# A two-layer transformer kernel on one core: first head loaded alone, shifts made inside the blend, norms in halves, expert products padded to 128 rows

### Which function is being tuned?

```python
def _layernorm(x, axis=-1, eps=1e-05):
    m = jnp.mean(x, axis=axis, keepdims=True)
    v = jnp.var(x, axis=axis, keepdims=True)
    return (x - m) / jnp.sqrt(v + eps)

def _mlp(h, wg, wu, wd):                       # F = 176, 16 experts + 1 shared
    return jax.nn.silu(h @ wg) * (h @ wu) @ wd

def _adaptive_sparse_attn(xn, w_qkv, alpha_head, w_out):
    ...
    attn = jnp.einsum('bhqd,bhkd->bhqk', q, k) / math.sqrt(DK)
    dense = jnp.einsum('bhqk,bhkd->bhqd', jax.nn.softmax(attn, axis=-1), v)
    _, idx = jax.lax.top_k(attn, TOPK)
    ...
    attn_sp = jnp.where(keep, attn, jnp.float32(-1000000000.0))
    sparse = jnp.einsum('bhqk,bhkd->bhqd', jax.nn.softmax(attn_sp, axis=-1), v)
    gate = jax.nn.sigmoid(alpha_head)[None, :, None, None]
    out = gate * dense + (1.0 - gate) * sparse
```

### Which lines change?

Five edits in one. `norm_tokens` takes statistics, the power and the scaling in two halves of eight tiles. The experts' buffers are made ahead of the router, which loads them in four groups (12 transfers, not 51) and clears their padding on GpSimd; the down product's second part, its activations, the spread weights and the selector have 128 rows. In a unit TensorE waits once for `h_ready`, after two of the next unit's three products, then spreads the next weight. The search loads head 0 alone and clears only its upper rows by memset; the other heads' upper rows are copied by DMA from head 0's. `shift_rows` moves into `blend_heads`, beside the loads of the first head's stacks; clears go to GpSimd, in part.

```diff
@@ norm_tokens
+            half = NT // 2
+            for s in range(2):
+                tiles = range(s * half, (s + 1) * half)
+                for i in tiles:
+                    dve.bn_stats(stats[:, i], src[:, i]).then_inc(st, 1)
...
+                dve.tensor_scalar(var[:, hs], mv[:, hs, 1], LN_EPS, None, ALU.add).then_inc(mv_ready, 1)
             for i in range(NT):
+                if i % half == 0:
+                    dve.wait_ge(rstd_ready, i // half + 1)
...
+            for s in range(2):
+                hs = slice(s * (NT // 2), (s + 1) * (NT // 2))
+                pool.wait_ge(mv_ready, s + 1)
+                pool.tensor_tensor(rstd[:, hs], var[:, hs], c["powm"][:, hs], ALU.pow).then_inc(rstd_ready, 1)
@@ expert_buffers (new, called by route_top2)
+        "sel_ready": sem("e_sel"), "gu": sb("e_gu", [P, N, F0W]), "d0": sb("e_da", [P, N, D]), "d1": sb("e_db", [P, N, D]),
+        "w_t": sb("e_wt", [P, T], BF16), "sel": sb("e_sel", [P, E0, P], BF16), "pick": sb("e_pick", [3 * E0, E0]),
+        "h1": [sb(f"e_h1{b}", [P, BLK]) for b in range(2)]}
@@ route_top2
+            sp.wait_ge(w0["cleared"], 1)
+            for g, (first, last) in enumerate(((E0, E0 + 1), (0, 2), (2, 8), (8, E0))):
...
+                    sp.dma_start(buf[:, ns], ap[key][first:last].rearrange("e p f -> p e f")).then_inc(w0["loaded"][g], 16)
@@ experts0, TensorE
-                pe.matmul(spread_bank, sel[:, n - 1], w_t[:, b * BLK:(b + 1) * BLK], start=True, stop=True
+                pe.matmul(spread_bank, sel[0:P, n - 1], w_t[0:P, b * BLK:(b + 1) * BLK], start=True, stop=True
...
-                pe.matmul(out_bank, wd1[:, n], h1[k % 2][:], start=False, stop=(n == N - 1), skip_group_check=True
+                pe.matmul(out_bank, wd1[0:P, n], h1[k % 2][0:P], start=False, stop=(n == N - 1), skip_group_check=True
...
             for k in range(NB * N):
-                if k + 1 < NB * N:
-                    up(k + 1)
...
+                if more:
+                    up(k + 1, 0)
+                    up(k + 1, 1)
+                if turn:
+                    turn_out(k // N - 1)
+                pe.wait_ge(h_ready, k + 1)
+                if more and not turn:
+                    spread_weight(k + 1)
+                if more:
+                    up(k + 1, 2)
+                down(k)
+                if turn:
+                    spread_weight(k + 1)
@@ find_thresholds
+    HEADS = (slice(0, 1), slice(1, 4), slice(4, 8), slice(8, 12), slice(12, 16))
...
+            for g, hs in enumerate(HEADS):
+                if g:
+                    for st in (qs, ks):
+                        sp.dma_start(st[KROWS:P, hs], st[KROWS:P, 0:1].to_broadcast([P - KROWS, hs.stop - hs.start, T])
+                                     ).then_inc(loads[g], 16)
...
+                if g == 0:
+                    sp.wait_ge(loads[0], LOADED[0])
...
-                dve.memset(qs[64:P, 4 * g:4 * g + 4].rearrange("p h t -> p (h t)").bitcast(F32), 0.0).then_inc(q_cleared, 1)
+            dve.memset(qs[64:P, 0].bitcast(F32), 0.0).then_inc(q_cleared, 1)
...
-                pool.memset(ks[64:P, 4 * g:4 * g + 4].rearrange("p h t -> p (h t)").bitcast(F32), 0.0).then_inc(k_cleared, 1)
+            pool.memset(ks[64:P, 0].bitcast(F32), 0.0).then_inc(k_cleared, 1)
@@ blend_heads
+            sp.wait_ge(first_cleared, 2)
+            load_parts(0, 0)
+            for n in range(3):
+                sp.wait_ge(split, n + 1)
+                for k in range(2):
+                    sp.dma_start(shifts[k][n].rearrange("(g p) t -> p g t", g=2), third[n][:, 2 * k:2 * k + 2]
+                                 ).then_inc(stored, 16)
+            sp.wait_ge(stored, 96)
+            load_shifts(0, 0)
...
+            pool.memset(k_th[0][64:P].bitcast(F32), 0.0).then_inc(cleared, 1)
...
-            for t in k_m + k_th + q:
-                dve.memset(t[64:P].bitcast(F32), 0.0).then_inc(zeroed, 1)
...
+            dve.tensor_tensor(thr[:], thr[:], mx_all[:], ALU.min).then_inc(step, 1)
+            dve.memset(k_m[0][64:P].bitcast(F32), 0.0).then_inc(first_cleared, 1)
+            dve.memset(q[0][64:P].bitcast(F32), 0.0).then_inc(first_cleared, 1)
+            dve.wait_ge(taken, 1)
```

More of the change, by code:

```diff
@@ L154, in _ @@
         def _(dve):
-            for i in range(NT):
[L156 to L163, removed]
+            half = NT // 2
[3 more added lines that the diff above has]
+                    dve.bn_stats(stats[:, i], src[:, i]).then_inc(st, 1)
+                for i in tiles:
+                    dve.wait_ge(st, s * NT + i - s * half + 1)
+                    dve.bn_aggr(mv[:, i], stats[:, i]).then_inc(st, 1)
+                dve.wait_ge(st, (s + 1) * NT)
+                hs = slice(s * half, (s + 1) * half)
+                dve.tensor_scalar(var[:, hs], mv[:, hs, 1], LN_EPS, None, ALU.add).then_inc(mv_ready, 1)
+            for i in range(NT):
+                if i % half == 0:
+                    dve.wait_ge(rstd_ready, i // half + 1)
                 dve.tensor_scalar(dst[:, i], src[:, i], mv[:, i, 0:1], rstd[:, i:i + 1],
@@ L631, in _, with expert_buffers, sb @@
             take_y(NT - 1, 1)
+def expert_buffers(nc, c, sem):
+    N = E0 + 1
+    hold = ExitStack()
+    def sb(name, shape, dt=F32):
+        return hold.enter_context(nc.sbuf_tensor(name, shape, dt))
+    c["experts0"] = {
+        "hold": hold, "loaded": [sem(f"e_loaded{g}") for g in range(4)], "cleared": sem("e_cleared"),
+        "sel_ready": sem("e_sel"), "gu": sb("e_gu", [P, N, F0W]), "d0": sb("e_da", [P, N, D]), "d1": sb("e_db", [P, N, D]),
+        "w_t": sb("e_wt", [P, T], BF16), "sel": sb("e_sel", [P, E0, P], BF16), "pick": sb("e_pick", [3 * E0, E0]),
+        "h1": [sb(f"e_h1{b}", [P, BLK]) for b in range(2)]}
+    return c["experts0"]
 def route_top2(nc, c, sem, ap, hn_t, weight, ps):
     EN = E0
+    w0 = expert_buffers(nc, c, sem)
     loaded, scored = sem("r_loaded"), sem("r_scored")
@@ L653, in _ @@
             sp.dma_start(rb[:], ap["router_b"].to_broadcast([P, EN])).then_inc(loaded, 16)
+            sp.wait_ge(w0["cleared"], 1)
+            for g, (first, last) in enumerate(((E0, E0 + 1), (0, 2), (2, 8), (8, E0))):
+                n = (first + 1) % (E0 + 1)
+                ns = slice(n, n + last - first)
+                for buf, key in ((w0["gu"], "w_gu"), (w0["d0"], "w_d0"), (w0["d1"][0:F0R], "w_d1")):
+                    sp.dma_start(buf[:, ns], ap[key][first:last].rearrange("e p f -> p e f")).then_inc(w0["loaded"][g], 16)
+        @block.gpsimd
+        def _(pool):
+            pool.memset(w0["d1"][:].rearrange("p n d -> p (n d)"), 0.0).then_inc(w0["cleared"], 1)
+            pool.memset(w0["sel"][:].rearrange("p e q -> p (e q)").bitcast(F32), 0.0).then_inc(w0["cleared"], 1)
+            pool.memset(w0["w_t"][:].bitcast(F32), 0.0).then_inc(w0["cleared"], 1)
+            pool.memset(w0["h1"][0][:], 0.0).then_inc(w0["cleared"], 1)
+            pool.memset(w0["h1"][1][:], 0.0).then_inc(w0["cleared"], 1)
         @block.tensor
@@ L690, in _ @@
             dve.memset(onesb[:], 1.0)
+            pick = w0["pick"]
+            then(dve.tensor_tensor(pick[:], c["ident"][0:3 * E0, 0:E0], c["ident"][0:3 * E0, E0:2 * E0], ALU.add))
+            then(dve.tensor_tensor(pick[:], pick[:], c["ident"][0:3 * E0, 2 * E0:3 * E0], ALU.add))
+            dve.wait_ge(w0["cleared"], 2)
+            dve.tensor_copy(w0["sel"][0:3 * E0], pick[:].unsqueeze(2).to_broadcast([3 * E0, E0, P])).then_inc(w0["sel_ready"], 1)
             dve.wait_ge(loaded, 32)
@@ L722, in experts0 @@
     N, PARTS = E0 + 1, 3 * E0
-    loaded = [sem(f"e_loaded{n}") for n in range(N)]
-    step, split, sel_ready = sem("e_step"), sem("e_split"), sem("e_sel")
+    w0 = c["experts0"]
+    loaded, cleared, sel_ready = w0["loaded"], w0["cleared"], w0["sel_ready"]
+    wgu, wd0, wd1, w_t, sel, h1 = (w0[k] for k in ("gu", "d0", "d1", "w_t", "sel", "h1"))
+    step, split = sem("e_step"), sem("e_split")
     w_turned, w_taken = sem("e_wturned"), sem("e_wtaken")
@@ L739, in experts0 @@
         h0 = [sb(f"e_h0{b}", [P, BLK]) for b in range(2)]
-        h1 = [sb(f"e_h1{b}", [F0R, BLK]) for b in range(2)]
         out_t = sb("e_out", [P, BLK])
@@ L743, in experts0, with group, up @@
         block = ctx.enter_context(nc.Block())
[L745 to L754, removed]
+        def group(n):
+            return 0 if n == 0 else 1 if n < 3 else 2 if n < 9 else 3
         @block.tensor
         def _(pe):
-            def up(k):
+            def up(k, part):
                 b, n = k // N, k % N
[L760 to L763, removed]
+                if b == 0 and part == 0:
+                    pe.wait_ge(loaded[group(n)], 48)
                 o, r = ps[:, 3 * (k % 2):3 * (k % 2) + 3], hn_t[:, b * BLK:(b + 1) * BLK]
-                pe.matmul(o[:, 0], wgu[:, n, 0:P], r, start=True, stop=True)
-                pe.matmul(o[0:64 + F0R, 2], wgu[:, n, 2 * P:F0W], r, start=True, stop=True)
```

(191 more changed lines are left out.)

24 lines of the change are left out of this document (10 added, 14 removed).

### Where does the old version spend its time?

The page is one execution under the profiler, slowest core; times in us unless marked ns, Lnnn a source line. Parts: engine busy times, 40 slices in busy tenths (PEclk is TensorE's granted clock), DMA queues, the critical chain, the costliest instruction groups (busy, mean ns, idle before and its releaser), DMA issues. The chain is left out here.

```text
span 3844.7 us, 57403 instructions
## 1 busy us (share of the span) xinstructions
PE 3100.1 (81%) x15554; PEld 1238.0 (32%) x15554; DVE 2801.0 (73%) x7002; ACT 2416.4 (63%) x3507; POOL 1178.7 (31%) x3736
## 2 busy tenths in 40 slices
PE   6999799954777777777777777307999999999879
PEld 1577333331222222222222222002333333333354
DVE  3466455555999999999999999886666666666516
ACT  2465122226999999999999999304555555555420
POOL 0121000034777777777677777200000000000000
PEclk9799899976999999999999999658999999999889
DMA  0000100015400000000000000001000000000000
GB/s 19 7 0 1 50 1 0 0 41 67 125 1 1 0 0 0 0 0 0 0 0 1 0 0 1 0 3 30 10 19 9 19 9 19 9 19 9 13 19 12
DMA packets 24347, 49.71 MB, mean 13 GB/s; under 512 B 6144, under 2 KB 13872, under 8 KB 24080
## 3 DMA queue, kind: packets, MB, share of 16 engines
q1 hardware_dynamic: 24208, 48.24, 5.2%
HBM read 34.20 MB, written 14.02 MB: 13 GB/s over the span
## 5 line engine op out<-in xcount | busy, mean ns | idle before, releaser
L1729 DVE SCALAR_TENSOR_TENSOR b_em<-banks,b_e 128x512 f32<-128x512 f32 x1024 | 650.6, 683 | 333.7 <-ACT b_e L1669 191.6
L1222 DVE MAX8 f_cand<-banks 128x8 f32<-128x256 f32 x2048 | 761.3, 416 | 91.0 <-PE banks L1105 88.2
L1669 ACT ACTIVATE b_e<-banks 128x512 f32<-128x512 f32 x1024 | 536.9, 605 | 452.9 <-PE banks L1583 452.9
L1105 PE MATMUL banks<-f_k,f_q 128*128 (+1 forms) x2048 | 563.1, 423 | 55.9 <-DMA f_k<-parts_k 46.9
L1214 DVE TENSOR_SCALAR_CACHE_REDUCE f_s<-banks 128x2048 f32<-128x2048 f32 x256 | 580.9, 2269 | 33.8 <-PE banks L1105 33.8
L1122 PE MATMUL banks<-f_ones,f_reject 128*128 128x512 bf16 x1024 | 377.7, 387 | 205.4 <-DVE f_cand L1222 195.8
L1163 ACT ACTIVATE f_unused<-f_s,nt 128x2048 bf16<-128x2048 f32 x256 | 509.0, 1988 | 50.9 <-DVE f_s L1214 50.9
L1177 ACT ACTIVATE f_s<-f_s,nt 128x2048 bf16<-128x2048 f32 x256 | 508.9, 1988 | 3.8 <-POOL nt L1360 3.6
L1171 ACT ACTIVATE f_unused<-f_s,f_b1s 128x2048 bf16<-128x2048 f32 x256 | 509.1, 1989 | 3.2 <-POOL f_b1s L1342 3.2
L1606 PE MATMUL banks<-b_e,b_v 128*32 128x512 f32 x2048 | 490.6, 598 | 0.0
L1607 PE MATMUL banks<-b_em,b_v 128*32 128x512 f32 x2048 | 490.6, 598 | 0.0
(11 more groups left out here) (370 smaller groups left out, 4541.8 us busy)
## 6 DMA issues: line engine op xcount, KB each, us to landing
f_q<-parts_q SPq DMA_DIRECT2D x36, 128.0 KB
f_k<-parts_k SPq DMA_DIRECT2D x36, 128.0 KB
stacks_q<-f_q SPq DMA_DIRECT2D x4, 1152.0 KB
stacks_k<-f_k SPq DMA_DIRECT2D x4, 1152.0 KB
b_km<-stacks_k SPq DMA_DIRECT2D x16, 288.0 KB
b_q<-stacks_q SPq DMA_DIRECT2D x16, 288.0 KB
b_kt<-stacks_k SPq DMA_DIRECT2D x16, 288.0 KB
e_gu<-in_w_gu SPq DMA_DIRECT2D x17, 184.0 KB, 2.5
```

Of the source, the lines that this page charges most:

```text
L1105: return pe.matmul(ps[:, bank + j], qs[:, ds(h, 1), i * P:(i + 1) * P].rearrange("p a q -> p (a q)"), ks[:, ds(h, 1), j * BLK:(j + 1) * BL ...
L1222: dve.max(cand[t % 2][:, 8 * n:8 * n + 8], ps[:, NB + n // 2, (n % 2) * PART:(n % 2 + 1) * PART]).then_inc(near_read, 1)
L1669: act.activation(e[j % KEPT][:], ps[:, M_BANK[j % BATCH]], ACT.Exp).then_inc(exp_done, 1)
L1729: dve.scalar_tensor_tensor(out=em[j % KEPT][:], in0=ps[:, T_BANK[j % BATCH]], scalar=0.0, in1=e[j % KEPT][:], op0=ALU.is_ge, op1=ALU.mult) ...
```

### How fast was the old version?

| what | value |
|---|---|
| median of 3 runs | 3850.59 us (3844.91 to 3852.16) |
| profiled execution's own time | 3846.43 us |
| its span | 3844.7 us |
| TensorE busy | 3100.1 us (81%) |
| VectorE busy | 2801.0 us (73%) |
| ScalarE busy | 2416.4 us (63%) |
| GpSimd busy | 1178.7 us (31%) |

### What did the forecast say?

The prediction took TensorE, or what it waits for, to set the time at all four places changed. Its terms, 36 + 6 + 16 + 29 + 14 = 101 us off 3850.59, gave 3749 us, range 3722 to 3788 us.

### Faster or slower?

Run time went down by 2.9%.

The kernel after takes 3736.72 us (median of 4 runs, 3735.08 to 3739.32) against 3849.97 us (4 runs, 3844.91 to 3852.16): 113 us less, a ratio of 0.9708 with a 95% interval of 0.9696 to 0.972. The span of its profiled execution is 3737.6 us against 3844.7 us, 107 us less.

What follows compares the result with a forecast made beforehand.

Steps and rivals of the forecast that it cites:

- experts: Dense experts' units: 5.20 us falls to 4.6 us with every product on 128 rows, net 36 us saved.
- 0.3 us for the spread: Experts' unit: five times 0.86 us plus about 0.3 us, giving 4.6 us a unit.
- three block ends: Experts: the weight spread now comes late for VectorE there, so 2 us is taken off the saving.
- First expert weights: Experts' start: the 6.0 us wait for these weights goes, as they load under the router; 6 us saved.
- Search: Search's start: TensorE's 46.87 us wait shrinks with one head loaded first; 18 us left, 29 us saved.
- The stall on later heads: Search: later heads' clears crawl, stalling over 100 us before head 1 or 4; about 3870 us; slower given 0.03.
- Norms: Six norms: in halves, the second power runs under the first half's scaling; 2.7 us each, 16 us saved.
- Blend: Blend's start: of 25.60 us before the first score, clears move and parts load early; 14 us saved.

### Why was the prediction right?

The forecast was 3749 us (3850.59 less 101 is 3749.6), from a sum of five terms, 101 us; 3736.72 us were measured, 113 us less than before and 12 us below the forecast, inside its range. Each term was time on the way to the next stage that the change took away, and each was real; most were sized a little low.

**The main cause, experts: 42 us, forecast 36.** In the kernel before, TensorE alternated in each unit between matmuls with 128 rows of weights and two with 48. With only those two (the weight spread and the second down product) put back on 48 rows the kernel after took 3778.75 us instead of 3736.72, and its unit 5.20 us instead of 4.51. A weight load that changes between 48 and 128 rows began only when the running matmul was through (for the spread 0.95 us behind that matmul's start), where one that stays on 128 rows began under it (0.43 us behind). On 96 rows the kernel took 3736.76 us, so zeros up to row 96 do as well as up to row 128. The Trainium skill, TensorEngine Tiling (Array Packing), Key Properties, states that changing the tiling mode drains TensorE, and its Tiling Modes list arrays of 64 rows and of 128. The three runs agree with it, if 48 rows are taken as a 64-row mode and 96 as the whole array: four changes in a unit, 0.69 us. The modes themselves are not in the trace, so why the late load comes with 48 rows and not with 96 is not shown.

The forecast read from the timeline that time is lost around the 48-row matmuls, and that was right. It left 0.3 us for the spread and so 4.6 us for the unit; the spread holds up the next product by 0.21 us, and 64 units make 6 us of the miss. Inside a unit it took nothing for the new order with one wait, and that was right too: with the old order and three waits, all on 128 rows, the kernel took 3737.96 us and the unit 4.51 us. At the three block ends, where the weight spread now comes late for VectorE, it took off 2 us; against the old order they cost 2.8 us. On the timeline of the kernel after, TensorE waits 1.16 us at each for VectorE's last product:

```profile
660.58 0.69 DVE L911 TENSOR_TENSOR e_h<-banks,e_s 128x512 f32<-128x512 f32 x1
661.32 0.39 PE L812 MATMUL banks<-e_wt,e_sel 128*128 128x512 bf16 x1 [1.16 <-DVE e_h L911]
```

What the forecast did not see is that the new order wins as much at the end: VectorE's last addition starts 6.4 us after the last unit's third product instead of 9.8 us. So the order as a whole is worth nothing that can be seen. From the second unit's first product to that addition the experts took 353.7 us and take 310.6 us, 43 us less; the kernel before first, then the kernel after:

```profile
429.54 1.12 PE L765 MATMUL banks<-hn_t,e_gu 128*128 128x512 f32 x2 [0.71 <-ACT e_wt L834]
783.22 0.69 DVE L875 TENSOR_TENSOR x<-banks,x 128x512 f32<-128x512 f32 x1 [4.93 <-PE banks L793]
```

```profile
420.48 1.10 PE L799 MATMUL banks<-hn_t,e_gu 128*128 128x512 f32 x2 [0.91 <-issue]
731.05 0.69 DVE L916 TENSOR_TENSOR x<-banks,x 128x512 f32<-128x512 f32 x1 [3.41 <-PE banks L827]
```

**First expert weights: about 5 us, forecast 6.** The wait of 6.0 us for their transfers is gone, but 2.6 us pass at the change of stages, and the transposes and copies of the router's weights, which no longer wait for one another, win some back: from the start of the scaling in the norm before the router to the second unit's first product went 34.4 us, and go 29.6 us. No run undid this alone.

**Search: 32 us, forecast 29.** With the old start alone (four groups of four heads, all cleared by memset) the kernel after took 3768.59 us. Of TensorE's wait the forecast left 18 us, and 14.3 us were left. The 18 transfers of one head were issued from 800.4 to 807.4 us, and the first matmul ran 2.9 us later; with four heads a transfer, first issue to first matmul took 39.2 us. Clears fell from 3.47 to 0.91 us on VectorE ahead of the first transfer. The stall on later heads, which the forecast named as its strongest rival, did not come: the last heads' loads were issued at 894 us, while head 0 alone keeps the search busy to about 906 us, and from first to last score product the search takes 1544.0 us, as before (1544.1).

**Norms: 16 us, forecast 16.** With whole norms the kernel after took 3752.74 us. The power takes less time on fewer columns (2.92 us for 16, 1.66 us for 8), so the second half's fits under the first half's eight scalings. In the traces each scaling starts 2.9 us sooner, 4.6 us after the norm's first statistics instead of 7.5 us; the forecast said 2.7.

**Blend: 15 us, forecast 14.** With the old start the kernel after took 3752.03 us. The forecast took the 25.60 us for time between the end of the shifts and the first score. They are TensorE's idle time since the transposes in the shifts, so splits and stores lie in them too; VectorE's first clear of the blend came at 2597.5 us and the first score 19.3 us later:

```profile
2590.51 0.63 PE L1490 MATMUL banks<-ident,thr 128*128 128x128 f32 x2
2597.47 0.91 DVE L1681 MEMSET b_km<- 64x1024 f32 x1 [2.86 <-PEq L1463]
```

The size came out because the forecast left 11.6 us for stores and loads all the same. What is left, 10.7 us, is the chain that the change did not shorten: ScalarE's copy, splits, stores to HBM, and the shifts' load.

The four parts that were undone alone, 42.0, 16.0, 31.9 and 15.3 us, make 105 us of the 113 us, the early weights about 5 more; the last 3 us lie within the spread of single runs (4 us in the kernel after, 7 in the one before). The two traces add up as well: 43.1 us of the experts, 4.8 ahead of them, 17.4 in six norms, 32.6 ahead of the search (from the start of VectorE's last instruction before it to the first score 44.4 and now 11.8 us) and 14.9 ahead of the blend (from the last threshold to the first score 27.9 and now 12.9 us) are 112.8 us; the stage of the attention inputs took 5.5 us longer in the traced execution (50.0 against 44.5 us, at a granted clock of 0.74 against 0.84), which leaves 107.3, and the spans differ by 107.1 us. That stage took 44.6 to 49.9 us in other runs with the same norms, so the 5.5 us are no price of the change that the runs show. The terms could be added because the stages follow one another: where one starts earlier, all behind it do.

### What carries over to other kernels?

Look at the start-to-start time of matmuls in a busy stage, not at their busy time: TensorE counted as busy all through the units, and 0.69 of 5.20 us was still lost next to the matmuls with 48 rows. Padding those rows with zeros to 96 or 128 took no longer in the matmuls themselves (0.38 us against 0.39 for the spread), and the clears for it, 6.0 us on GpSimd, ran once, beside the router. At the head of a stage, load and clear only what its first step needs, and let the stage before issue loads that do not need its results.

### What did the runs show of the hardware that was not expected?

The loads of 8 rows by 4 heads passed slowly when alone and faster with copies between them: in the kernel before 65 GB/s with the DMA engines 0.51 busy (and 68 GB/s at 0.52 from 920 to 950 us, with the search running beside them), in the kernel after 198 GB/s at 0.65, copies counted. Windows of the two, before first (after the clock come DMA share and GB/s):

```profile
856.00:896.00 40.00, 0.94 (x3) 0.42 (x4) 10.81 (x22) 0.00 (x0) 9.66 (x4) 0.50 0.51 65
```

```profile
850.00:870.00 20.00, 15.21 (x53) 5.11 (x52) 18.46 (x52) 20.00 (x21) 13.95 (x47) 0.91 0.65 198
```

Copies make up less than half of the bytes there (1.8 MB beside 2.4 MB of loads in a group), so the loads themselves went faster, by an estimate from these shares at about 110 GB/s. Why is not shown.

Setting rows of 2048 bf16 to one took 1.76 us on VectorE (3 rows and 6 rows alike), and 0.91 us when the same bytes were written as 1024 f32, each holding two ones; the kernel before first:

```profile
L1684 DVE MEMSET b_km<- 3x2048 bf16 x2 | 3.5, 1765 | 0.9 <-DVE b_q L1681 0.5 <-issue 0.4
```

```profile
2509.50 0.91 DVE L1741 MEMSET b_km<- 3x1024 f32 x1 [0.27 <-issue]
```

The Trainium skill, VectorE: DVE Perf Modes, Zero memsets can be issued as uint32 (trn2), says that a memset takes one cycle per element whatever the type, so that zeros of two bytes pay off as words of four; these rows agree, and show it for a constant other than zero.
